# The row maxima of an attention kernel, taken over whole PSUM banks and one step of rests

**Profile.** How to read it: one execution, slowest core, us unless ns; L and a number is a source line. 1 busy time by engine, 2 the same in 40 slices (tenths; PEclk the granted TensorE clock), 3 DMA queues, 4 the chain that set the end, 5 groups by cost and what they waited for, 6 DMA issues and landing times. The chain is left out here.

```text
span 3640.9 us, 113633 instructions
## 1 busy us (share of the span) xinstructions
PE 3215.5 (88%) x46796; PEld 1752.4 (48%) x46796; DVE 2785.2 (76%) x4687; ACT 2544.0 (70%) x5345; POOL 492.9 (14%) x980
## 2 busy tenths in 40 slices
PE   3869899999989899999989999998999999899686
PEld 1434454555545455554545555454544545455343
DVE  4557878888887788888878888887877888788363
ACT  1637777777777777777777777777777777776462
POOL 2011111111111111111111111111111111110100
PEclk8959999999999999999999999999999999999897
DMA  5033333223242322324233232423323233321200
GB/s 157 18 112 93 109 89 106 86 62 100 77 114 84 106 86 57 104 77 114 84 107 91 56 100 77 114 84 107 89 54 104 77 106 91 107 80 34 76 11 4
DMA packets 126580, 309.55 MB, mean 85 GB/s; under 512 B 18116, under 2 KB 76152, under 8 KB 126072
## 3 DMA queue, kind: packets, MB, share of 16 engines
q1 hardware_dynamic: 126072, 302.29, 29.3%
HBM read 160.08 MB, written 142.15 MB: 83 GB/s over the span
## 5 line engine op out<-in xcount | busy, mean ns | idle before, releaser
L933 ACT ACTIVATE probs<-ST 128x512 f32<-128x512 f32 (+2 forms) x3584 | 1915.9, 587 | 697.5 <-PE ST L1351 690.1
L1062 DVE TENSOR_REDUCE mx<-MX 128x2 f32<-128x804 f32 x2048 | 1965.6, 992 | 458.0 <-PE MX L1319 441.1
L1373 PE MATMUL PV<-probs,VX 128*9 128x256 f32 x13312 | 1048.0, 387 | 2.5 <-ACT probs L933 1.3
L1351 PE MATMUL ST<-QX,KX 64*128 64x256 f32 (+1 forms) x6656 | 800.8, 315 | 207.9 <-ACT probs L933 120.5
L1319 PE MATMUL MX<-KX,QX 62*128 62x402 f32 x4096 | 855.6, 407 | 96.1 <-DMA KX<-key_rows 51.4
L1351 PEld LDWEIGHTS ST<-QX,KX 64*128 64x128 f32 (+1 forms) x6656 | 542.5, 184 | 578.6 <-ACT probs L933 456.0
L1319 PEld LDWEIGHTS MX<-KX,QX 62*128 62x128 f32 x4096 | 410.9, 190 | 407.6 <-DVE mx L1062 221.8
L1373 PEld LDWEIGHTS PV<-probs,VX 128*9 128x9 f32 x13312 | 197.9, 88 | 314.5 <-issue 225.8
L778 POOL CAST npart<-nm 128x8 fp32r<-128x8 f32 x192 | 50.1, 261 | 1243.4 <-DVE nm L1077 914.7
L981 ACT ACTIVATE wide_a<-ST,bias_gu 128x256 f32<-128x256 f32 x256 | 107.3, 471 | 104.3 <-PE ST L1300 104.3
L791 POOL TENSOR_SCALAR_AFFINE_SELECT probs<-probs 128x512 f32<-128x512 f32 x128 | 81.4, 636 | 721.9 <-ACT probs L933 720.1
(11 more groups left out here) (181 smaller groups left out, 2641.3 us busy)
## 6 DMA issues: line engine op xcount, KB each, us to landing
key_rows<-kpart SPq DMA_DIRECT2D x64, 1601.0 KB, 8.6
KX<-key_rows SPq DMA_DIRECT2D x256, 400.2 KB, 5.4
query_rows<-qpart SPq DMA_DIRECT2D x128, 256.0 KB, 2.5
QX<-query_rows SPq DMA_DIRECT2D x64, 256.0 KB, 3.9
ctx<-in_ctx SPq DMA_DIRECT2D x32, 384.0 KB
QS<-query_rows SPq DMA_DIRECT2D x32, 256.0 KB, 5.7
KS<-query_rows SPq DMA_DIRECT2D x32, 256.0 KB, 7.0
max_rows<-nT SPq DMA_DIRECT2D x384, 4.0 KB
```

Source lines behind the costliest of these rows:

```text
L933: a.activation(probs[0:rows, slot % P_RING, half * cols:(half + 1) * cols], act_bank(t, unit)[0:rows, 0:cols], ACT.Exp).then_inc(act_free, 1)
L1062: v.reduce_max(mx[:, k, first:first + QT * 4 + 1:QT * 4], banks[:, :, 0:MXW[n % 4]], AX_X).then_inc(dve_free, 1)
L1351: last = t_.matmul(banks[half][0:n, pair * (T - lo):(pair + 1) * (T - lo)], score_operand(keys, h, slice(tile * P, tile * P + n)), score_o ...
L1373: last = t_.matmul(PV[32 * j:32 * j + D + 1, lo:T], vals[0:n, tile, h, :], probs[0:n, k % P_RING, at * (T - lo):(at + 1) * (T - lo)], star ...
```

**Old kernel.**

| what | value |
|---|---|
| median of three runs | 3648.6 us (3646.89 to 3649.08) |
| the profiled execution: its time, its span | 3642.58 us, 3640.9 us |
| TensorE busy (PE) | 3215.5 us, 88% |
| TensorE weight loads (PEld), which overlap PE | 1752.4 us, 48% |
| VectorE busy (DVE) | 2785.2 us, 76% |
| ScalarE busy (ACT) | 2544.0 us, 70% |
| GpSimd busy (POOL) | 492.9 us, 14% |
| mean granted TensorE clock | 0.961 of full speed |

**Task.**

```python
att = jnp.einsum('bhqd,bhkd->bhqk', q, k) * scale      # q 256 tokens, k 1601 keys, 16 heads
y = jnp.einsum('bhqk,bhkd->bhqd', jax.nn.softmax(att, axis=-1), v)
```

**Change tried.** The 1,601 keys of a row were covered by four overlapping parts of 402 keys, one step for each part and for each group (a pair of heads and a tile of 128 tokens): 4 groups x 4 parts = 16 steps for a quad. After the change three parts of 512 keys, a whole bank each, make three steps for a group, and the last 66 keys of all four groups (two overlap the parts before) go into one further step of eight matmuls: 4 x 3 + 1 = 13 steps. The maxima are stored by parity of the head first, so the read of `max_rows` takes contiguous rows for each parity. The plan that spreads the steps over the slots is computed from the new number of steps.

```diff
--- before.py
+++ after.py
@@ -44,8 +44,9 @@
 EPS_LN, EPS_NORM, EPS_Q = 1e-5, 1e-8, 1e-5
 CHUNK = 512
 CHUNKS = [(c * CHUNK, min(CHUNK, NK - c * CHUNK)) for c in range(4)]
-MXW = [402, 402, 402, 402]
-MX0 = [0, 400, 800, 1199]
+WIDE = 3
+LAST_KEYS = 66
+WIDE_STEPS = HQ // 2 * QT * WIDE
 P_RING, ACT_RING, DVE_RING = 2, 3, 2
 EARLY = 1
 BASE = 1
@@ -58,7 +59,7 @@
     def __init__(self, cross, layer, quad, number, tile0, mx0):
         self.cross, self.layer, self.quad, self.number = cross, layer, quad, number
         self.tiles = KT if cross else QT
-        self.maxima = HQ // 2 * (QT * 4 if cross else 1)
+        self.maxima = WIDE_STEPS + 1 if cross else HQ // 2
         self.tile0, self.mx0 = tile0, mx0
 
 
@@ -660,7 +661,7 @@
                 src = max_rows[k].rearrange("(r h) n -> r h n", h=HQ)
                 blocks = slice(job.quad * HQ // 2, (job.quad + 1) * HQ // 2)
                 for parity in range(2):
-                    sp.dma_start(shift_rows(q, parity, blocks), src[:, parity:HQ:2, :]).then_inc(max_in[k], 16)
+                    sp.dma_start(shift_rows(q, parity, blocks), src[:, parity * HQ // 2:(parity + 1) * HQ // 2, :]).then_inc(max_in[k], 16)
 
             def turn(t):
                 for phase in range(2):
@@ -1057,12 +1058,14 @@
                 dve.wait_ge(dve_full, t.dve(item))
                 banks = dve_bank(t, item)[:, :].rearrange("p (b n) -> p b n", b=2)
                 if job.cross:
-                    pair, at = divmod(n, QT * 4)
-                    first = 2 * pair * QT * 4 + at
-                    v.reduce_max(mx[:, k, first:first + QT * 4 + 1:QT * 4], banks[:, :, 0:MXW[n % 4]],
-                                 AX_X).then_inc(dve_free, 1)
+                    by_row = mx[:, k, :].rearrange("p (b g c) -> p b g c", b=2, c=4)
+                    if n < WIDE_STEPS:
+                        v.reduce_max(by_row[:, :, n // WIDE, n % WIDE], banks[:, :, :], AX_X).then_inc(dve_free, 1)
+                    else:
+                        rest = banks[:, :, 0:HQ // 2 * QT * LAST_KEYS].rearrange("p b (g n) -> p b g n", n=LAST_KEYS)
+                        v.reduce_max(by_row[:, :, :, WIDE], rest, AX_X).then_inc(dve_free, 1)
                 else:
-                    out = mx[:, k, 2 * n * PARTS:2 * (n + 1) * PARTS].rearrange("p (b r) -> p b r", b=2)
+                    out = mx[:, k, 0:HQ * PARTS].rearrange("p (b g r) -> p b g r", b=2, r=PARTS)[:, :, n, :]
                     v.reduce_max(out, banks[:, :, 0:PARTS * P].rearrange("p b (r n) -> p b r n", r=PARTS),
                                  AX_X).then_inc(dve_free, 1)
                 if n == job.maxima - 1:
@@ -1312,12 +1315,19 @@
 
                 banks = fill_dve(t, (job.layer, job.number, n))
                 if job.cross:
-                    pair, q, c = n // (QT * 4), n // 4 % QT, n % 4
-                    keys, at, side = MXW[c], MX0[c], QX[job.layer]
-                    for j in range(2):
-                        h = job.quad * HQ + 2 * pair + j
-                        last = t_.matmul(banks[:, j * CHUNK:j * CHUNK + keys], max_operand(side, h, slice(q * P, (q + 1) * P)),
-                                         max_operand(KX, h, slice(at, at + keys)), start=True, stop=True)
+                    side = QX[job.layer]
+                    if n < WIDE_STEPS:
+                        groups, keys, first = [n // WIDE], CHUNK, n % WIDE * CHUNK
+                    else:
+                        groups, keys, first = range(HQ // 2 * QT), LAST_KEYS, NK - LAST_KEYS
+                    for at, group in enumerate(groups):
+                        pair, q = divmod(group, QT)
+                        for j in range(2):
+                            h = job.quad * HQ + 2 * pair + j
+                            last = t_.matmul(banks[:, j * CHUNK + at * keys:j * CHUNK + (at + 1) * keys],
+                                             max_operand(side, h, slice(q * P, (q + 1) * P)),
+                                             max_operand(KX, h, slice(first, first + keys)), start=(at == 0), stop=True,
+                                             skip_group_check=True)
                 else:
                     for j in range(2):
                         for at in (0, 2 * P):
```

**After the run.** The edit cost 1.0% of the run time.

The kernel became slower: 3688.6 us (3673.47 to 3695.76, four runs) against 3648.84 us, a ratio of 1.0104 with a 95% interval of 1.0071 to 1.0136, about 38 us (the two medians are 39.8 us apart). The profiled execution has a span of 3687.8 us, 46.9 us more than the one before.

A forecast was written before the change was run, and what follows sets the result against it. The prediction took TensorE to bound the kernel and summed 3648.6 - 20 (VectorE's maxima) - 38 (dropped steps' waits) + 30 (rests' short matmuls) to about 3620 us, with a range of 3572 to 3668 us.

The forecast's parts named there:

- The columns and loads of TensorE hardly move: TensorE's matmuls for the maxima, per job: 12,816 columns after against 12,864 before, weight loads staying at 32.
- VectorE's maxima get 67 us cheaper in all: VectorE's maxima: a job from 15.9 to 15.3 us, 67 us less in all; a third credited, 20 us.
- Each of 384 steps had its own wait: TensorE's wait for a bank at each dropped step: 0.1 us net a step, 38 us back.
- The rests' short matmuls cost up to 39 us: Rests' step on TensorE: exposed weight loads, up to 0.3 us a job, 39 us in all; 30 in the sum.
- The way to the other side: Rests' loads fully exposed, dropped waits hidden before, 512-column steps delaying scores: near 3690 us; slower by over 0.2% 0.25.
- the two gains: The 20 us credited for VectorE's cheaper maxima and the 38 us for the dropped steps' waits on TensorE.

The follow-up runs named there:

- the narrow run: Kernel before with 384 second steps dropped in the 16-step plan's slots, twelve steps at 402 columns, the thirteenth two matmuls of 264: 3572.39 us, ratio 0.9812.

**Why the prediction failed.**

The main cause of the loss: the twelve steps that were made wide cost more than the three dropped steps of a quad gave back. In the change's own plan, the steps made as narrow as before (402 columns) put the kernel at 3608.3 us, 36 us below the kernel before; the wide steps add 74 us to that, which is the 38 us of the change. VectorE's longer maximum (1.22 us for 0.99) is the larger part, 47 to 59 us by the order in which it is taken, TensorE's wider matmuls 15 to 27 us. Of the 38 us, 21 go when the rests are multiplied as two matmuls in place of eight short ones (3662.6 us).

The parts can also be taken one by one with the steps kept in the slots that had them before: dropping the steps alone -69 us (3572.4 us, a ratio of 0.9812), making the twelve steps wide +98 us (to 1.0080), the rests as eight short matmuls +34 us (to 1.0173); the plan's own placement then gives 25 us back, to the 1.0104 that was measured for the change, +38 us.

Point by point:

- *The columns and loads of TensorE hardly move.* Right: its busy time is 3212.4 us against 3215.5.
- *VectorE's maxima get 67 us cheaper in all, a wide one taking 1220 ns and the rests 710 ns, and a third of that is credited, 20 us.* This is one of the two terms that failed. The sizes were right (1222 and 704 ns; VectorE's busy time fell by 41 us), the credit had the wrong sign. With TensorE held at 402 columns, the long reading alone costs 59 us; with VectorE held at 402 columns, the wide matmuls alone cost 27 us; both together 74 us. The sum counted only VectorE's total. TensorE's wait comes step by step: right behind the scores it stands still until the maximum two buffers back has ended, 0.21 us in one slot of the trace, and its idle time at these steps is 58.2 us after against 38.1 before, and 18.1 us where VectorE reads only 402 columns. In that slot the key projection behind the step then reached ScalarE late; TensorE's wait for ScalarE ahead of the scores rose over the run from 124.3 to 147.7 us, but that the one makes the other is argued, not shown.
- *Each of 384 steps had its own wait, worth 0.1 us net, 38 us back.* This is the other term that failed, with what it left out: the columns of the dropped steps were counted as moved at no cost. Together the two terms made the regrouping a gain of 58 us; measured without the short matmuls of the rests it cost 16 us (3662.6 us, a ratio of 1.0045), and 29 us in the slots of before (3673.7 us). The waits that the 0.1 us was taken from, 84.0 us over 240 places, are idle time of the weight loads; the matmuls there idled for less than 7 us beside their waits for VectorE and for transfers. With the change in the slots of before they fell to 44.4 us over 99 places, and that kernel took 3707.65 us. Dropping 384 narrow steps, and 138 columns from the thirteenth of each quad, did give 69 us. The columns alone can account for that: 110 columns are 41 ns in the mean matmul (407 to 448 ns) and 50 ns in the timeline (0.45 to 0.50 us), 0.37 to 0.45 ns a column, and 384 x 402 + 128 x 138 = 172,000 columns are 64 to 77 us by this estimate. No run separates them from the waits, or from the 376 us that VectorE was spared there. In the change these columns come back with the wide steps.
- *The rests' short matmuls cost up to 39 us; some 30 us were put into the sum as the loss beside a gain.* The mechanism was right: with the rests as two matmuls of 264 columns the kernel took 3662.6 us, 21 us less; with the steps in the old slots the difference was 34 us.
- *The way to the other side was named with 3690 us* (loads exposed, dropped waits worth nothing, the coarse steps holding back the work behind them) and the measured time is 3688.6. Its three parts are near what happened, except that the wide steps hurt through VectorE's length more than through TensorE's columns, and the rests cost 21 us where it has the loads fully exposed. No sum stood behind its 3690, so that the figure is this close is in part luck. It had a chance of 0.25 because the two gains were counted without a row that showed them at the place where TensorE waits last.

Not the cause, as far as tried: the placement of the 13 steps by slot. Another weight for VectorE's other work in the plan that spreads the steps made it 3699.98 us, the slots of before 3707.65 us; whether some other plan is better was not tried. And the time for which a step holds its own bank is not the whole of VectorE's part: with the maximum over 402 columns and unrelated work after the bank's release, 215 us of VectorE's time in all, 25 us of the 47 us came back.

What stays open: why nearly the same columns and VectorE time cost 98 us when they are added to the twelve steps and gave 69 us when three steps were dropped (the lower granted clock of the narrow run hides some 7 to 9 us of either, by estimate). The dropped ones were second steps at a slot's end, and of a turn's 104 steps kept, 90 stand right behind the scores, ahead of work that feeds ScalarE; one slot of the trace fits. In the change's own plan 82 of the 104 stand there, and with wide steps it is 25 us faster (13 us with the rests as two matmuls), which fits too. But the two plans differ in more than that, and no run moved steps between these places alone.

The page "Perfetto Trace Analysis" of the Trainium skill (Identifying the Most-Contended Engine) calls the engine of the highest occupancy the one to optimize first, but judges TensorE's headroom by its rate of operations or the share of its weight loads, not by its matmuls' busy time. Read so, the page after has weight loads at 47% and VectorE at 74%, and VectorE comes first; the runs agree, since 0.23 us more in each of VectorE's maxima cost 59 us with TensorE's work unchanged. The page "TensorE: Matmul & The Clock Gate" of the Trainium skill (LDWEIGHTS) says that a load takes time by its columns, whatever the rows, about 107 ns for 128 columns by its formula, an estimate. In the trace eight loads took 0.56 us and, with the rests as two matmuls, two took 0.22 us, so 0.11 us for each further pair on the two halves of the rows: this agrees if the two loads of a pair run side by side. A single load's own entry in the trace is longer, 0.19 us in the mean.

**What to carry to other kernels.**

Regrouping the same columns into fewer, larger steps can gain only what a step costs beyond its columns, and here the larger steps cost more than the dropped ones gave; measure both first, by leaving steps out with the others unchanged and by widening one engine's part alone. Where a busy engine waits in order for a buffer that another one empties, price the longer single instruction at that wait and not the other engine's total. Idle time of weight loads while the matmuls run on is no gain to count on: here 40 us of it went and the kernel was slower. Remainders gathered into one step keep all their weight loads: eight matmuls of 66 columns held up the next work for 0.50 us, two of 264 columns for 0.24 us.

**What the runs showed of the hardware.**

- Dropping 384 steps of two matmuls (and 138 columns of 128 others) gave 69 us, about 0.18 us a step, where their columns alone are 0.17 to 0.20 us by the timeline and the mean matmul. A fixed price of a step beyond its columns does not show, and is not excluded either: TensorE's busy time fell by 0.31 us a step, and its idle time rose.
- Short operations of VectorE overlap those around them, by some 0.09 us at either end in one stretch of the trace: an operation of 210 ns behind each of 1536 maxima raised its busy time by 215 us, 0.14 us each.
- A maximum over two overlapping views of 256 columns took as long as one over 512 (1225 ns median in both kernels), so its length goes by the elements read, here 1024, and not by the columns behind them, 804.
